# Masking the next image's magnitudes between the products of two spectra

## The chip, the core and the metric

The kernel runs on one core of a Trainium2 chip. The metric is the device time of one execution in microseconds (us); three runs of the kernel before took 8145.45, 8146.35 and 8161.42 us, median 8146.35. The engines of the core take their instructions in order and wait for each other through semaphores: TensorE (PE in the profile, PEld for its weight loads), VectorE (DVE), ScalarE (ACT), GpSimd (POOL) and SyncE (SP), the last two used for transfers here.

## The reference

Eight images of 192 channels of 128 x 128 pixels go through two layers, each added to its input. Layer 0 is a normalised attention over columns, layer 1 a block of Fourier transforms. The change lies in layer 1, in the part that mixes the channels of two spectra. `Fre` is a fractional Fourier transform of 16 channels, `fre` a real Fourier transform of 16 others:

```python
mag, pha = (jnp.abs(Fre), jnp.angle(Fre))
mag_out = _c1x1(_c3x3(mag * mask1, mag_s_w, mag_s_b) * mask1 + _c1x1(mag * mask2, mag_f_w, mag_f_b) * mask2, mag_w, mag_b)
pha_out = _c1x1(pha, pha_w, pha_b)
Fre_out = jax.lax.complex(mag_out * jnp.cos(pha_out), mag_out * jnp.sin(pha_out))
...
fm, fp = (jnp.abs(fre), jnp.angle(fre))
mo = _c1x1(fm, conv_1_w, conv_1_b)
po = _c1x1(fp, conv_1_w, conv_1_b)
x_1o = jnp.fft.irfft2(jax.lax.complex(mo * jnp.cos(po), mo * jnp.sin(po)), s=(H, W))
```

`mask1` is 1 in a window of 90 x 90 pixels in the middle, `mask2` is its complement. Magnitudes and angles are computed in the stage before, the inverse transforms in the stage behind.

## The kernel before

Layer 1 is three programs one after the other with a barrier between them: `forward`, `mix`, `inverse_and_project`. The stage in question is `mix` (from line 1426). It takes one image after the other, B = 8 in all. The 128 partitions hold 8 blocks of 16 rows times 16 channels, so a 1x1 convolution is one product with a block-diagonal 128 x 128 matrix. The first spectrum has 16 x 128 = 2048 elements per partition, the second 16 x 65 = 1040; each is worked in four pieces (512 and 260 columns).

For one image the engines do, each in the order of its own code:

- SyncE loads the angles `a0`, `a1` once TensorE is done with the last image's (`ang_done`), then the magnitudes `in1` with their edge rows in 22 transfers once VectorE's two masks of the image before are done (`masked`), then `g1`, the second spectrum's magnitudes.
- TensorE does eight angle products into two banks `mpA` (L1524), which ScalarE moves to `v` (L1566). Behind the wait for `masked` come four times nine products of the 3x3 convolution into `mpS` and one of the outside part into `mpG` (`spatial`, L1533 and L1535), the four products of the mixing weights into `mpM` (`outer`, L1540), and four products of the second spectrum's magnitudes into the same two banks `mpM` (L1550). Each product into `mpM` waits until VectorE has read the bank (`parts`).
- VectorE masks the magnitudes: `mh = in1 * msk` (L1585) and `mf = in1 - mh` (L1587). Then it reduces the angles `v` to one turn in five instructions (`u`, `v`, `r`, L1592 to L1600), waits for ScalarE's sine and cosine, joins the two parts of the magnitude (`combine`) and multiplies magnitude by cosine and sine (`polar_out`, L1626): `polar_out(0, j)` for the first spectrum, `polar_out(1, j)` for the second, four pieces of two products each. `mh` waits for the image's loads (`mag_in`) and until the convolution of the image before has read its masked input (`sg_done`).
- ScalarE computes `sn`, `|r|` and `cs` (L1570 to L1573). GpSimd stores the result `mixed` to memory (L1507) when all of an image's products are there.

`by_image` (line 25) writes a body out for the first image and puts the others into a loop; the order within an image is that of the code.

Of the kernel before, what the change touches and what calls it, by code (L numbers as in the profile page):

```python
# [17 lines left out]
def at_least(eng, sem, n):  # L18

    if not (isinstance(n, int) and n <= 0):  # L20
        eng.wait_ge(sem, n)
# [8 lines left out]
def by_image(eng, B, body, last=None):  # L30

    body(0, None)
    if B > 1:
        with eng.Fori(1, B) as b:
            body(b, b - 1)
    if last:
        last(B - 1)
# [1388 lines left out]
def mix(nc, ctx, B, mag, pha, m1, m2, blocks, bias, spec):  # L1426
# [41 lines left out]
    with nc.Block() as block:  # L1468

        @block.sync  # L1470
        def _(sp):
            for dst, src in ((wb, blocks), (bs, bias), (msk, m1), (mo, m2)):
                sp.dma_start(dst[:], src).then_inc(m_const, 16)
            sp.wait_ge(m_clear, 1)

            def body(b, before):

                at_least(sp, ang_done, b * NP_)
                sp.dma_start(a0[:], pick(pha[0], b).rearrange("q c r w -> (q c) (r w)")).then_inc(ang_in, 16)
                sp.dma_start(a1[:], pick(pha[1], b).rearrange("q c r w -> (q c) (r w)")).then_inc(ang_in, 16)  # L1480

                at_least(sp, masked, b * 2)
                src = pick(mag[0], b)
                for q in range(RB):
                    p = slice(q * FC, (q + 1) * FC)
                    sp.dma_start(in1[p, 1:RR + 1, 1:W + 1], src[q]).then_inc(mag_in, 16)

                    if q:
                        sp.dma_start(in1[p, 0:1, 1:W + 1], src[q - 1][:, RR - 1:RR, :]).then_inc(mag_in, 16)
                    if q < RB - 1:  # L1490
                        sp.dma_start(in1[p, RR + 1:RR + 2, 1:W + 1], src[q + 1][:, 0:1, :]).then_inc(mag_in, 16)

                at_least(sp, pm_done, b * NP_)
                sp.dma_start(g1[:], pick(mag[1], b).rearrange("q c r w -> (q c) (r w)")).then_inc(g1_in, 16)

            by_image(sp, B, body)
# [80 lines left out]
        @block.vector  # L1577
        def _(dve):
            dve.wait_ge(m_const, 64)

            def body(b, before):
                dve.wait_ge(mag_in, 16 * LOADS * (b + 1))

                at_least(dve, sg_done, 4 * b)
                dve.tensor_tensor(mh[:], in1[:], msk[:], ALU.mult).then_inc(masked, 1)  # L1585
                dve.wait_ge(masked, 2 * b + 1)
                dve.tensor_tensor(mf[:].rearrange("p (r w) -> p r w", r=RR), in1[:, 1:RR + 1, 1:W + 1],  # L1587
                                  mh[:, 1:RR + 1, 1:W + 1], ALU.subtract).then_inc(masked, 1)

                dve.wait_ge(ang_moved, (b + 1) * NP_)  # L1590
                at_least(dve, trig, b * TRIG)
                dve.tensor_scalar(u[:], v[:], 1 / (2 * PI), MAGIC, ALU.mult, ALU.add).then_inc(red, 1)  # L1592
                dve.wait_ge(red, b * RED + 1)
                dve.tensor_scalar(u[:], u[:], MAGIC, None, ALU.subtract).then_inc(red, 1)
                dve.wait_ge(red, b * RED + 2)
                dve.scalar_tensor_tensor(out=v[:], in0=u[:], scalar=-TURN_HI, in1=v[:], op0=ALU.mult, op1=ALU.add).then_inc(red, 1)
                dve.wait_ge(red, b * RED + 3)
                dve.scalar_tensor_tensor(out=r[:], in0=u[:], scalar=-TURN_LO, in1=v[:], op0=ALU.mult, op1=ALU.add).then_inc(red, 1)
                dve.wait_ge(red, b * RED + 4)
                dve.tensor_scalar(r[:], r[:], 3.1415925, -3.1415925, ALU.min, ALU.max).then_inc(red, 1)  # L1600

                def combine(j):
                    dve.wait_ge(sg_done, 4 * b + j + 1)

                    at_least(dve, pm_done, b * NP_ + max(j - 1, 0))
                    rows = slice(4 * j, 4 * j + 4)
                    win = slice(W0, W0 + WIN)
                    in_rows = lambda t, w: t.rearrange("p (r w) -> p r w", w=w)
                    dve.scalar_tensor_tensor(out=tw[:, j % 2], in0=in_rows(pS[j % 2][:, 0:4 * WIN], WIN), scalar=bs[:, 0:1],
                                             in1=msk[:, 4 * j + 1:4 * j + 5, W0 + 1:W0 + 1 + WIN], op0=ALU.add,  # L1610
                                             op1=ALU.mult).then_inc(tcomb, 1)
                    dve.scalar_tensor_tensor(out=ta[:, j % 2], in0=in_rows(pG[j % 2][:], W), scalar=bs[:, 1:2], in1=mo[:, rows, :],
                                             op0=ALU.add, op1=ALU.mult).then_inc(tcomb, 1)
                    dve.wait_ge(tcomb, b * 8 + 2 * j + 2)
                    dve.tensor_tensor(ta[:, j % 2, :, win], ta[:, j % 2, :, win], tw[:, j % 2], ALU.add).then_inc(t_ready, 1)

                def polar_out(k, j):
                    dve.wait_ge(pm_done, b * NP_ + 4 * k + j + 1)
                    if j == 0 and k == 0:
                        dve.wait_ge(trig, (b + 1) * TRIG)  # L1620

                        at_least(dve, spec_out, 16 * RB * b)
                    c = slice(AT[k] + j * PIECE[k], AT[k] + (j + 1) * PIECE[k])
                    rows = lambda t: t.rearrange("p (r w) -> p r w", r=4)
                    for part, t in enumerate((cs, sn)):
                        dve.scalar_tensor_tensor(out=out[:, 4 * j:4 * j + 4, part, k * W:k * W + FW[k]],  # L1626
                                                 in0=rows(pM[j % 2][:, 0:PIECE[k]]), scalar=bs[:, 2:3] if k == 0 else bs[:, 4:5],
                                                 in1=rows(t[:, c]), op0=ALU.add, op1=ALU.mult).then_inc(parts, 1)

                combine(0)  # L1630
                for j in range(4):
                    if j < 3:
                        combine(j + 1)
                    polar_out(0, j)
                for j in range(4):
                    polar_out(1, j)

            by_image(dve, B, body)


def steps(eng, B, body, last):
# [440 lines left out]
```

## Time and profile before

| | |
|---|---|
| median of three runs | 8146.35 us |
| profiled execution, its own time | 8151.74 us |
| its span, first to last instruction | 8150.2 us |
| TensorE / VectorE busy over the span | 7303.8 / 6970.8 us |
| granted TensorE clock, mean | 0.955 |
| `mix`, TensorE / VectorE busy, 6849 to 7253 us | 317.61 / 260.55 us |
| the same stretch, granted clock | 0.91 |

Most of the span is layer 0, in which VectorE and TensorE are both near 90% busy. The mixing stage lies between 6849 and 7253 us. Its eight images follow each other in turns of 43 to 45 us. A time in a row of the timeline is counted from the start of the span.

### The profile page before, as it was taken

Reading aid. Unit: us, or ns where it says so; the run is one execution under the profiler, and the core shown is the slowest. Engines: PE = TensorE matmul, PEld = TensorE weight load, DVE = VectorE, ACT = ScalarE, POOL = GpSimd, SP = SyncE. Lnnn points to the kernel's source line nnn. Section 1 sums busy time; section 2 is a strip of 40 time slices with the busy share of each in tenths; the row PEclk is TensorE's granted clock in tenths of the full one; section 3 lists DMA queues with packets and bytes.
Section 4 is the critical chain, followed back from the end, with each engine's and each line's share of the span. In section 5 each row is a group of like instructions: output and inputs, shape, how many; then the busy total and the mean of one; then the engine's idle time right before and its main releaser. Section 6 shows DMA issues by size and latency. Waiting matters only on the chain. (4 is left out here: it accounts for less than half of the span.)

```text
span 8150.2 us, 131006 instructions
## 1 busy us (share of the span) xinstructions
PE 7303.8 (90%) x47606; PEld 4417.0 (54%) x47606; DVE 6970.8 (86%) x6662; ACT 3479.7 (43%) x5666; POOL 504.4 (6%) x894
## 2 busy tenths in 40 slices
PE   5888999999999999999999999999988883878897
PEld 3555555555555555555555555555644442445554
DVE  6998999999999989999998999899727887745454
ACT  2444444444444444444444444444336562221111
POOL 0000000000000000000000000000001221001111
PEclk9999999999999999999999999999999996989998
DMA  4111232222232222222222322122266763549998
GB/s 111 56 53 52 82 90 87 73 78 90 63 94 82 90 70 86 83 79 85 78 86 66 99 76 81 58 72 72 74 188 184 185 166 80 149 125 316 317 325 304
DMA packets 476736, 938.92 MB, mean 115 GB/s; under 512 B 89181, under 2 KB 257550, under 8 KB 458382
## 3 DMA queue, kind: packets, MB, share of 16 engines
q1 hardware_dynamic: 406158, 674.72, 27.7%
q0 software_dynamic: 68480, 256.17, 10.3%
q8 instruction: 354, 5.80, 0.3%
q14 instruction: 208, 1.70, 0.1%
q10 hardware_dynamic: 1536, 0.53, 0.0%
HBM read 586.87 MB, written 277.09 MB: 106 GB/s over the span
## 5 line engine op out<-in xcount | busy, mean ns | idle before, releaser
L781 DVE SCALAR_TENSOR_TENSOR dwo<-y,wdw,dwo 128x1016 f32<-128x1016 f32 (+1 forms) x4096 | 4904.9, 1275 | 95.0 <-ACT dwo L574 95.0
L312 PE MATMUL py<-xA,wqA 128*128 128x512 f32 (+1 forms) x2720 | 1285.5, 595 | 66.9 <-ACT yn L602 27.2
L367 PEld LDWEIGHTS pV<-band,yv 128*128 128x128 f32 x9216 | 1206.0, 191 | 184.5 <-issue 134.0
L367 PE MATMUL pV<-band,yv 128*128 128x192 f32 (+2 forms) x9216 | 1239.8, 294 | 29.2 <-ACT vT L606 27.1
L564 ACT ACTIVATE y<-py 128x512 f32<-128x512 f32 (+1 forms) x1088 | 565.2, 570 | 1037.3 <-PE py L318 1037.1
L318 PE MATMUL py<-xB,wqB 64*128 64x512 f32 (+2 forms) x2720 | 761.8, 622 | 0.0
L312 PEld LDWEIGHTS py<-xA,wqA 128*128 128x128 f32 x2720 | 467.8, 194 | 501.4 <-issue 398.2
L340 PE MATMUL pS<-dwo 64*128 64x128 f32 x8192 | 580.4, 296 | 167.4 <-DVE dwo L781 167.4
L656 ACT ACTIVATE sq<-dwo 128x1024 f32<-128x1024 f32 x512 | 540.1, 1055 | 359.9 <-DVE dwo L781 186.2
L340 PEld LDWEIGHTS pS<-dwo 64*128 64x128 f32 x8192 | 531.9, 205 | 293.8 <-DVE dwo L781 256.5
L574 ACT ACTIVATE dwo<-y,wdw 128x1024 f32<-128x1024 f32 x512 | 558.9, 1145 | 0.0
L382 PEld LDWEIGHTS pO<-aT,vT 128*48 128x48 f32 x7520 | 395.0, 124 | 270.3 <-issue 259.7
L382 PE MATMUL pO<-aT,vT 128*48 128x128 f32 x7520 | 514.5, 280 | 11.5 <-ACT o L620 5.6
L611 ACT ACTIVATE vT<-pV 128x512 f32<-128x512 f32 x256 | 153.0, 597 | 839.1 <-PE pV L367 839.1
L1934 DVE TENSOR_TENSOR pxA<-pp,pxA 128x512 f32<-128x512 f32 x256 | 174.2, 689 | 364.0 <-PE pp L1850 363.9
L1850 PE MATMUL pp<-ct,w2s 96*128 96x512 f32 x768 | 387.4, 644 | 105.5 <-DMA ct<-cat 99.4
L318 PEld LDWEIGHTS py<-xB,wqB 64*128 64x128 f32 x2720 | 218.9, 188 | 481.4 <-issue 477.6
L392 PE MATMUL pP<-o,wp 128*128 128x512 f32 x960 | 446.2, 606 | 0.0
L288 POOL DMA_DIRECT2D sA<-x_in x112 | 63.8, 569 | 4786.3 <-DVE bn L766 4786.3
L348 PE MATMUL pV<-eye,dwo 128*128 128x128 f32 x2048 | 341.0, 290 | 2.9 <-ACT vT L606 2.9
L348 PEld LDWEIGHTS pV<-eye,dwo 128*128 128x128 f32 x2048 | 218.2, 142 | 228.8 <-issue 209.0
L326 PE MATMUL pS<-sq,qkmask 128*32 128x256 f32 x4096 | 329.9, 394 | 7.7 <-ACT sq L656 7.7
(212 smaller groups left out, 7560.4 us busy)
## 6 DMA issues: line engine op xcount, KB each, us to landing
rA<-x_in SPq DMA_DIRECT2D x138, 512.0 KB, 4.4
x<-rA SPq DMA_DIRECT2D x128, 512.0 KB, 2.9
fxA<-x SPq DMA_DIRECT2D x128, 512.0 KB, 4.1
pxA<-x SPq DMA_DIRECT2D x64, 1024.0 KB, 10.1
out<-pxA POOLq DMA_DIRECT2D x64, 1024.0 KB, 9.1
yv<-yn SPq DMA_DIRECT2D x2016, 32.0 KB, 1.9
xA<-x_in SPq DMA_DIRECT2D x112, 512.0 KB, 3.9
sA<-x_in POOLq DMA_DIRECT2D x112, 512.0 KB, 3.9
```

Source lines behind the costliest of these rows:

```text
L312: pe.matmul(py[m][:, 0:k * W], wqA[:, t * 128:t * 128 + 128], xA[s][:, (r0 - first) * W:(r0 - first + k) * W], start=True, stop=False)
L318: pe.matmul(py[m][:, 0:k * W], wqB[half, t * 128:t * 128 + 128], xB[s][half, c:c + k * W], start=False, stop=True).then_inc(y_done, 1)
L340: pe.matmul(pS[a][:, u * W:(u + 1) * W], dwo[64 * a:64 * a + 64, tq, r, :], dwo[64 * a:64 * a + 64, tk, r, :], start=(first and r == 0), s ...
L348: mm = pe.transpose(pV[:, r * 128:(r + 1) * 128], dwo[:, UNITS[u][0], 4 * h + r, :], eye[:])
L367: mm = pe.matmul(pV[:, at:at + part.stop - part.start], block[:, dw:dw + W], band[:, n, dw, part], start=(c == 0 and dw == 0 and part.stop ...
L382: mm = pe.matmul(out[64 * a:64 * a + HC, r * W:(r + 1) * W], vT[:, R * i + 4 * j + r, 2 * p + a, :], aT[:, 2 * p + a, :], start=True, stop ...
L392: mm = pe.matmul(pP[(3 * i + j) % 2][:], wp[:, p, 0:CA], src[:, p, j * 512:(j + 1) * 512], start=(p == 0), stop=(p == 1))
L564: act.activation(y[:, t, r0:r0 + k, :], py[n % 2][:, 0:k * W], ACT.Copy).then_inc(y_moved, 1)
L574: act.activation(dwo[:, t], y[:, t, 1:R + 1, :], ACT.Copy, scale=wdw[:, t, 4:5]).then_inc(centre, 1)
L656: act.activation(sq[:], dwo[:, UNITS[u][k]].rearrange("p r w -> p (r w)"), ACT.Square).then_inc(sq_ready, 1)
L781: dve.scalar_tensor_tensor(out=out, in0=y[:, t, dh:dh + R, lo + dw - 1:hi + dw - 1], scalar=wdw[:, t, 3 * dh + dw:3 * dh + dw + 1], in1=ou ...
L1850: pe.matmul(ps[(PIECES * i + k) % BANKS][:], w[:, q, :], ct[:, s, j * 512:(j + 1) * 512], start=True, stop=True).then_inc(done, 1)
```

## The change

The two masks of an image become a function `mask(b)` of their own. The first image's masks are issued ahead of everything, as before. Those of each further image are issued in the image before it, between the products of its first spectrum (`polar_out(0, j)`) and those of its second (`polar_out(1, j)`). The loop now covers the images from the second to the last but one, and the last image, which has no successor, is written out behind it. The waits and the instructions themselves are the same, and nothing changes in the code of the other engines.

```diff
@@ -1578,7 +1578,7 @@
         def _(dve):
             dve.wait_ge(m_const, 64)
 
-            def body(b, before):
+            def mask(b):
                 dve.wait_ge(mag_in, 16 * LOADS * (b + 1))
 
                 at_least(dve, sg_done, 4 * b)
@@ -1587,6 +1587,7 @@
                 dve.tensor_tensor(mf[:].rearrange("p (r w) -> p r w", r=RR), in1[:, 1:RR + 1, 1:W + 1],
                                   mh[:, 1:RR + 1, 1:W + 1], ALU.subtract).then_inc(masked, 1)
 
+            def body(b, nxt):
                 dve.wait_ge(ang_moved, (b + 1) * NP_)
                 at_least(dve, trig, b * TRIG)
                 dve.tensor_scalar(u[:], v[:], 1 / (2 * PI), MAGIC, ALU.mult, ALU.add).then_inc(red, 1)
@@ -1632,10 +1633,18 @@
                     if j < 3:
                         combine(j + 1)
                     polar_out(0, j)
+                if nxt is not None:
+                    mask(nxt)
                 for j in range(4):
                     polar_out(1, j)
 
-            by_image(dve, B, body)
+            mask(0)
+            body(0, 1 if B > 1 else None)
+            if B > 2:
+                with dve.Fori(1, B - 1) as b:
+                    body(b, b + 1)
+            if B > 1:
+                body(B - 1, None)
```

VectorE at the start of the loop's body, before: the masks `mh` and `mf` stand ahead of `u`, the first instruction of the angle reduction.

```order
L34 UNCONDITIONAL_BRANCH
L34 ISA
L21 REGISTER_ALU [waits mag_in]
L1585 TENSOR_TENSOR mh<-in,msk 128x2340 [waits sg_done]
L1586 ISA
L1587 TENSOR_TENSOR mf<-in,mh 128x2048 [waits masked]
L1590 REGISTER_ALU
L21 REGISTER_ALU [waits ang_moved]
L1592 TENSOR_SCALAR u<-v 128x3088 [waits trig]
```

The same place now (line numbers are those of the changed kernel):

```order
L1644 UNCONDITIONAL_BRANCH
L1644 ISA
L21 REGISTER_ALU [waits ang_moved]
L1593 TENSOR_SCALAR u<-v 128x3088 [waits trig]
L1594 ISA
L1595 TENSOR_SCALAR u<-u 128x3088 [waits red]
```

The body of an image begins with the reduction of the angles. VectorE between the two spectra's products in the loop, before (`128x4x128` is a piece of the first spectrum, `128x4x65` one of the second):

```order
L1626 SCALAR_TENSOR_TENSOR mixed<-mpM,bs,cs 128x4x128 [waits pm_done]
L1626 SCALAR_TENSOR_TENSOR mixed<-mpM,bs,sn 128x4x128
L1618 REGISTER_ALU
L1626 SCALAR_TENSOR_TENSOR mixed<-mpM,bs,cs 128x4x65 [waits pm_done]
L1626 SCALAR_TENSOR_TENSOR mixed<-mpM,bs,sn 128x4x65
```

And now:

```order
L1627 SCALAR_TENSOR_TENSOR mixed<-mpM,bs,cs 128x4x128 [waits pm_done]
L1627 SCALAR_TENSOR_TENSOR mixed<-mpM,bs,sn 128x4x128
L1582 ISA
L21 REGISTER_ALU [waits mag_in]
L1585 TENSOR_TENSOR mh<-in,msk 128x2340 [waits sg_done]
L1586 ISA
L1587 TENSOR_TENSOR mf<-in,mh 128x2048 [waits masked]
L1619 REGISTER_ALU
L1627 SCALAR_TENSOR_TENSOR mixed<-mpM,bs,cs 128x4x65 [waits pm_done]
L1627 SCALAR_TENSOR_TENSOR mixed<-mpM,bs,sn 128x4x65
```

The masks, now those of the next image, stand between the last product of the first spectrum and the first product of the second, with their two waits.

## Rows read from the trace of the kernel before

**Rows 1.** The head of the profile's page.

```profile
span 8150.2 us, 131006 instructions
```

**Rows 2.** Waits, 6850 to 7260 us: waiter, awaited; total us, times, longest us.

```profile
DVE u L1592 <- ACT v L1566: 9.6, 7, 1.4
...
PEld mpM L1550 <- DVE mixed L1626: 23.9, 31, 1.1
...
PE mpS L1533 <- DVE mf L1587: 5.8, 1, 5.8
```

**Rows 3.** Timeline, one turn: start, us, engine, line, instructions [idle before <-releaser].

```profile
7000.40 0.48 DVE L1626 SCALAR_TENSOR_TENSOR mixed<-mpM,bs,cs 128x260 f32<-128x260 f32 x1
...
7000.53 1.50 PE L1550 MATMUL mpM<-g,wb 128*128 128x260 f32 x4 [0.68 <-DVE mixed L1626]
...
7001.33 0.30 PEld L1550 LDWEIGHTS mpM<-g,wb 128*128 128x128 f32 x2 [0.50 <-DVE mixed L1626]
...
7002.22 0.71 PE L1550 MATMUL mpM<-g,wb 128*128 128x260 f32 x2 [0.18 <-DVE mixed L1626]
...
7002.78 4.51 PE L1524 MATMUL mpA<-a,wb 128*128 128x512 f32 x10
...
7003.77 2.58 DVE L1585 TENSOR_TENSOR mh<-in,msk 128x2340 f32<-128x2340 f32 x1
...
7006.38 2.29 DVE L1587 TENSOR_TENSOR mf<-in,mh 128x2048 f32<-128x2048 f32 x1
...
7009.25 1.38 PE L1533 MATMUL mpS<-mh,wb 128*128 128x360 f32 x4
7009.45 0.48 ACT L1566 ACTIVATE v<-mpA,bs 128x260 f32<-128x260 f32 x1 [0.36 <-PE mpA L1524]
...
7010.05 1.77 DVE L1592 TENSOR_SCALAR u<-v 128x3088 f32<-128x3088 f32 x1 [1.38 <-ACT v L1566]
```

**Rows 4.** Timeline, the first image of the stage.

```profile
6864.45 5.81 PE L1524 MATMUL mpA<-a,wb 128*128 128x512 f32 x10 [95.19 <-DMA a<-pha]
...
6872.61 0.48 ACT L1566 ACTIVATE v<-mpA,bs 128x260 f32<-128x260 f32 x1 [0.36 <-PE mpA L1524]
...
6873.39 2.60 DVE L1585 TENSOR_TENSOR mh<-in,msk 128x2340 f32<-128x2340 f32 x1 [39.12 <-DMA in<-mag]
...
6878.23 1.76 DVE L1592 TENSOR_SCALAR u<-v 128x3088 f32<-128x3088 f32 x1
...
6878.38 8.78 PE L1533 MATMUL mpS<-mh,wb 128*128 128x360 f32 x18 [5.80 <-DVE mf L1587]
```

**Rows 5.** Windows of TensorE: length, busy us (instructions), granted clock, DMA share, GB/s.

```profile
6874.00:6874.50 0.50, 0.00 (x0) 0.83 0.72 156
...
6884.00:6884.50 0.50, 0.50 (x2) 0.50 0.01 3
6884.50:6885.00 0.50, 0.50 (x3) 0.93 0.47 140
...
6980.00:6981.00 1.00, 1.00 (x3) 0.57 0.86 303
...
7173.00:7174.00 1.00, 0.18 (x1) 1.00 0.00 1
```

**Rows 6.** Timeline: two turns' first masks, and their first outer products.

```profile
6916.49 2.59 DVE L1585 TENSOR_TENSOR mh<-in,msk 128x2340 f32<-128x2340 f32 x1
...
6936.73 1.12 PE L1540 MATMUL mpM<-ta,wb 128*128 128x512 f32 x2 [2.04 <-DVE ta L1615]
...
6959.21 2.58 DVE L1585 TENSOR_TENSOR mh<-in,msk 128x2340 f32<-128x2340 f32 x1
...
6979.60 1.57 PE L1540 MATMUL mpM<-ta,wb 128*128 128x512 f32 x2 [2.03 <-DVE ta L1615]
```

**Rows 7.** Timeline, the turn before the last image: its last load, its T.

```profile
7171.54 0.46 SPq L1489 DMA_DIRECT2D in<-mag  x1
...
7176.80 0.48 DVE L1626 SCALAR_TENSOR_TENSOR mixed<-mpM,bs,cs 128x260 f32<-128x260 f32 x1
```

## The prediction

> **What bounds the kernel now.** The change touches only the mixing stage, so I first looked for the stage in the timeline: the first mask starts 6873.39 us into the span [rows 4], and the next-to-last image's second spectrum is reached at 7176.80 [rows 7], so eight images fill about 350 us of 8150.2 [rows 1], and seven turns from one image to the next are all that the change can act on. The second view is the list of waits in this stage [rows 2]. The reader is to see three things there: TensorE waited for the masks (mf) once in eight images; VectorE waited for ScalarE's v before u in seven turns, 1.4 us at the longest; and the weight loads of the second spectrum's products waited 31 times for VectorE's products. The third view is one turn in order of time [rows 3]. I call T the start of VectorE's first product of the second spectrum (7000.40). From there the chain runs:
>
> - TensorE's products of the second spectrum are in pairs of banks, so the third waits for VectorE's first pair at T (its weight load at 7001.33 waited 0.50 us for it) and the fourth, at 7002.22, for the second pair;
> - TensorE takes its work in order, so the next image's angle products start only behind the fourth, at 7002.78, and their last piece leaves ScalarE at 7009.45 + 0.48 = 7009.93;
> - VectorE's u starts at 7010.05. The argument reduction, the two sines and everything up to the next T hang on u.
>
> So T to u takes 9.65 us, and nothing in it is the masks: they run from 7003.77 to 7006.38 + 2.29 = 7008.67, beside the angle products, and VectorE is then idle for 1.38 us more until v is there. The products of the 3x3 convolution (mpS) begin at 7009.25 with no wait, directly behind the angle products. The masks are hidden at their old place.
>
> **The change part by part.** Seven of the eight pairs of masks go from in front of u to in front of the second spectrum's products, that is to T. The first image keeps its own at the old place, the last image has none to do for a successor. No instruction of computation is added or removed; the third copy of the image's code (the last image stands outside the loop now) I cost at nothing, since VectorE is idle before u anyway; without that cover it would be a single stall and not one per turn.
>
> *What leaves the old place:* 4.9 us of VectorE time that lay under the angle products. Worth 0: u waits for v, not for the masks.
>
> *What comes to T:* the pair of masks. Its price where another instruction follows at once is shown by the first image: mh starts at 6873.39, u at 6878.23, so 4.84 us [rows 4]. At T this has no cover. Behind the masks in VectorE's queue stand the eight products of the second spectrum; the third and fourth matmul of that spectrum wait for the first four of these, and the angle products stand behind those matmuls. The whole chain of T to u therefore follows unchanged, 4.84 us later: 4.84 + 9.65 = 14.49 us. From u to the next T nothing is altered. Seven turns: 7 x 4.84 = 33.9 us.
>
> *The masks' own waits.* They need the loads of the next image at T, 3.4 us earlier than now. In the tightest turn the last load was issued at 7171.54, between 7173 and 7174 the transfers had run dry (1 GB/s), and T was 7176.80 [rows 5, 7]: some 2.8 us of margin. SyncE's order of loads starts from the end of the angle products, which moves with the chain, so the margin stays; cost 0, and each us that it is overdrawn is a us per turn. The other condition, that the image's convolution has been done, holds since the last first-spectrum product needs it. The early release of the input buffer does not start loads sooner, since in SyncE's order they stand behind those that wait for the angle products.
>
> *The clock.* TensorE now rests between the second and the third product of the second spectrum: from about T + 0.9 (the middle of the row at 7000.53, which holds the second and the third) to T + 4.84 + 0.93 = T + 5.8, some 4.9 us, where it waited 0.50 [rows 3]. What such rests do is shown at two places. In the first image TensorE rested 5.80 us for the masks [rows 4], and the granted clock went from 1.00 to 0.50 (from 2.4 to 1.2 GHz) in the half-microsecond at 6874.0 and came back after 6884.5 [rows 5]. Before the first product of the outer weights (L1540) it rests 2.04 us in every turn: in the turn at 6936.73 the clock stayed up, in that at 6979.60 it fell [rows 5, 6]; of the seven such rests, four fell. A rest of 4.9 us is nearer to 5.80 than to 2.04, so I take a fall in all seven turns. Its price on this chain: the angle products that began at half clock took from 6864.45 to 6872.61 + 0.48 = 6873.09, 8.64 us [rows 4]; those at full clock 7009.93 - 7002.78 = 7.15 [rows 3]. That is 1.5 us, times 7 = 10.4. The ends: 0, if the clock stays up or comes back in time, and, by the longest half-clock stretch under work, 6878.38 to 6884.5 = 6.1 us, of which half is lost, 3.06 x 7 = 21.4. I stay at 1.5, as it was measured on the very products concerned.
>
> The Trainium skill, page TensorE: Matmul & The Clock Gate, section on HAM oscillation, says that a wait inside a loop that lets the clock fall makes the work behind it start at half clock at every pass. By that rule all seven turns pay, 10.4 us; by the share of the outer rests, four in seven, it would be 6.0 us and the sum 39.9. The outer rests agree with the rule only in part.
>
> *The outer rests' falls.* A fall there makes a turn longer: 7003.77 - 6959.21 = 44.56 with it, 6959.21 - 6916.49 = 42.72 without [rows 3, 6], 1.84 us. Four now; none would give back 7.4 us, all seven would cost 5.5 more. The new turn has another length, so which ones fall can change; no reason for a side, I take 0.
>
> **Sum:** 33.9 + 10.4 + 0 = 44.3 us. Ends: 33.9 - 7.4 = 26.5 and 33.9 + 21.4 + 5.5 = 60.8. The profiled execution took 8151.74 us (its span and 1.54 around it), so 8196.0 for the same execution; the median of the three runs shown, 8146.35, lies 5.4 lower, so the forecast is 8190.7, with ends 8172.9 and 8207.2.
>
> **Rivals.** *The clock stays up in the new rest.* For it: three of the seven outer rests did no harm, and a short product stands in front of the rest. Against: the rest is over twice as long as those. Then only the masks count: 33.9, 8180.2 us. Chance 0.20.
>
> *TensorE gains what VectorE loses.* The convolution products need the masks; if each image's start were held as the first image's was, masks that are ready early would save up to 5.80 us in each of seven turns, 40.6 us, 8105.8. It decides where the masks end later than the angle products. For it: the 5.80 us of the first image. Against: the wait stands in the list once, and the masks at 7008.67 end before TensorE gets free at 7009.25. Chance 0.04.
>
> *Another loop has the slack.* If loads set the turn, not the chain over u, the masks would slip into time that is lost anyway, and the time stays at 8146. For it: VectorE is idle for some of each turn. Against: the loads are in before T, and VectorE's idle times end with results of the same chain. Chance 0.06.
>
> **How the numbers follow.** Forecast 0.70, the rivals 0.20, 0.04 and 0.06. The first rival's 8180 lies between the ends, so a range of 8173 to 8207 leaves out the last two and the tails. A difference under 0.2%, 16 us, can't be told from none here: slower 0.90, same 0.06, faster 0.04.
>
> **What would show it.** In the changed profile mh follows the last product of the first spectrum at once in seven turns and the products of the second start 4.84 us later; the third product on L1550 waits about 4.9 us for VectorE instead of 0.50; the idle time before u is over 6 us instead of 1.38; the masks no longer lie beside v; the turn is 48 to 51 us. The clock term holds if the granted clock is at 0.50 when the angle products begin, and they take over 8 us. It is wrong if mh waits for loads at T, if the idle time before u stays at 1.4 us, or if the stage's turns keep their 42.7 to 44.6 us.

## The result, and the profile after

The changed kernel takes 8192.83 us (median of five runs, 8184.49 to 8200.5) against 8146.35 (five runs, 8143.54 to 8161.42): ratio 1.0055, 95% interval 1.0043 to 1.0067. It is slower by 46.5 us; 44.3 had been worked out. The profiled execution took 8184.49 us.

| | before | after |
|---|---|---|
| median | 8146.35 us | 8192.83 us |
| span of the profiled execution | 8150.2 us | 8182.9 us |
| TensorE / VectorE busy over the span | 7303.8 / 6970.8 us | 7308.8 / 6970.3 us |
| mixing stage, first mask to end of VectorE's last product | 349.69 us | 399.15 us |
| VectorE busy in `mix` | 260.55 us | 260.55 us |
| granted clock in `mix` | 0.91 (6849 to 7253 us) | 0.86 (6844 to 7297 us) |

VectorE does the same 260.55 us of work in the stage, which has become 49.5 us longer; the span beside [rows 1] is 8182.9 us. The waits of the changed kernel, 6830 to 7300 us (waiter, awaited; total us, times, longest us), beside [rows 2]:

```profile
PEld mpM L1550 <- DVE mixed L1627: 55.6, 31, 5.3
DVE u L1593 <- ACT v L1566: 52.5, 7, 7.8
...
PE mpM L1550 <- DVE mixed L1627: 40.2, 17, 4.9
DVE mh L1585 <- DMA in<-mag: 39.3, 1, 39.3
...
PE mpS L1533 <- DVE mf L1587: 7.0, 1, 7.0
```

The weight loads of the second spectrum's products waited 31 times, as before, but 55.6 us instead of 23.9, and VectorE now waits 52.5 us in seven turns ahead of `u` where it waited 9.6. TensorE waited for the masks once, as before, and the masks waited for loads only in the first image: neither side of the moved step gained or lost anything there. One turn of the changed kernel in order of time (start, us, engine, line, instructions, in brackets the idle time before and what released it), beside [rows 3]:

```profile
7007.22 2.58 DVE L1585 TENSOR_TENSOR mh<-in,msk 128x2340 f32<-128x2340 f32 x1
...
7007.36 0.71 PE L1550 MATMUL mpM<-g,wb 128*128 128x260 f32 x2 [0.67 <-DVE mixed L1627]
...
7009.84 2.29 DVE L1587 TENSOR_TENSOR mf<-in,mh 128x2048 f32<-128x2048 f32 x1
...
7012.05 0.48 DVE L1627 SCALAR_TENSOR_TENSOR mixed<-mpM,bs,cs 128x260 f32<-128x260 f32 x1
...
7012.98 2.10 PE L1550 MATMUL mpM<-g,wb 128*128 128x260 f32 x4 [4.91 <-DVE mixed L1627]
...
7014.87 5.96 PE L1524 MATMUL mpA<-a,wb 128*128 128x512 f32 x10
...
7023.19 0.48 ACT L1566 ACTIVATE v<-mpA,bs 128x260 f32<-128x260 f32 x1 [0.36 <-PE mpA L1524]
...
7023.79 1.77 DVE L1593 TENSOR_SCALAR u<-v 128x3088 f32<-128x3088 f32 x1 [7.79 <-ACT v L1566]
```

T is 7007.22, the first instruction behind the last product of the first spectrum. The masks put the first product of the second spectrum at 7012.05, 4.83 us later; TensorE's third product there (with the fourth in one row, x4) waits 4.91 us; the angle products begin at 7014.87, and `u` at T + 16.57 where it stood at T + 9.65. The granted clock in the same turn (length, TensorE busy us, instructions, granted clock, DMA share, GB/s), beside [rows 5]:

```profile
7010.00:7011.00 1.00, 0.00 (x0) 1.00 0.00 0
7011.00:7012.00 1.00, 0.00 (x0) 0.77 0.00 0
7012.00:7013.00 1.00, 0.02 (x1) 0.50 0.00 0
...
7017.00:7018.00 1.00, 1.00 (x2) 0.50 0.97 344
7018.00:7019.00 1.00, 1.00 (x3) 0.82 0.97 120
```

In the rest it falls from 1.00 (2.4 GHz) to 0.50 (1.2 GHz), and it is back only after 7018. Two turns' rests ahead of the outer products, beside [rows 6]:

```profile
6936.69 1.12 PE L1540 MATMUL mpM<-ta,wb 128*128 128x512 f32 x2 [2.05 <-DVE ta L1616]
...
7037.85 1.12 PE L1540 MATMUL mpM<-ta,wb 128*128 128x512 f32 x2 [2.04 <-DVE ta L1616]
```

These rests are as long as before. Behind the first the clock stayed up; behind the second it fell to 0.50 in the microsecond from 7039.

All turns together, each cut at T, at the first product of the second spectrum (P) and at `u`:

| sum over | before, us | after, us | difference |
|---|---|---|---|
| T to P, seven turns | 0 | 33.81 | +33.8 |
| P to `u`, seven turns | 67.57 | 80.23 | +12.7 |
| `u` to next T, eight images | 273.83 | 276.82 | +3.0 |

The masks cost 4.82 to 4.84 us in every turn. P to `u` was 9.55 to 9.70 us and is 10.52 in the first turn and 11.45 to 11.75 in the others. `u` to T takes 33.17 us where the clock stays up behind the outer rest and 34.86 where it falls; of the seven rests from the second image on, four fell before and six now.

The sum, 49.5 us, is the growth of the stage, and the span grew by only 32.7: the first mask came 5.5 us earlier (6867.85 instead of 6873.39), and what follows the stage took 915.9 us instead of 927.1. That last part took from 919 to 941 us in the profiled executions of the other kernels below, in no order with their form, so I take it for scatter. The medians' difference of 46.5 is the better measure of the whole and the sum over turns that of the change.

### The profile page after: what moved, and what is told of

The parts are those of the page before. It is cut to its first block and busy times, and to the rows that moved or that the text cites. A ratio compares the mean times of both kernels' runs of the same rounds, so it can differ in the third digit from the quotient of the medians.

```text
span 8182.9 us, 130984 instructions
## 1 busy us (share of the span) xinstructions
PE 7308.8 (89%) x47606; PEld 4424.4 (54%) x47606; DVE 6970.3 (85%) x6662; ACT 3480.5 (43%) x5666; POOL 504.6 (6%) x894
## 3 DMA queue, kind: packets, MB, share of 16 engines
q14 instruction: 210, 1.71, 0.1%
```

## The experiments

Theory A is that of the prediction: the price arises since the third and fourth products of the second spectrum, and behind them on TensorE the next image's angle products, hang on VectorE's first four products of that spectrum. The other theories are named in the expectations. Each of these kernels is the changed one with the edit shown, unless the text says that it starts from the kernel before or has the masks at their old place. The runs were made in two groups, beside which the kernel before took 8135.11 us (first four kernels, 24 runs) and 8130.43 us (last four, 11 runs). The mixing stage is measured as in the table above, from the start of the first `mh` on.

**Where in the second spectrum the masks stand.** The masks were moved one piece later, and two:

```diff
-                if nxt is not None:
-                    mask(nxt)
                 for j in range(4):
                     polar_out(1, j)
+                    if nxt is not None and j == 0:
+                        mask(nxt)
```

> The changed kernel with the next image's masks one piece later: behind the first piece of the second spectrum (polar_out(1, 0)), ahead of the other three. Theory A (the hinge is TensorE's order: the next image's angle products stand behind the fourth product of the second spectrum, and that one waits for VectorE's second piece): the third product is released early now, but the fourth still stands behind the masks, so the whole 4.84 us stays in the chain and TensorE still rests some 5 us; the stage from the first mask to the last product 395 to 400 us, as in the changed kernel (399.1), time about 8190. Theory B (what costs is the number of products of the image that come behind the masks): six instead of eight of them are delayed, so about a quarter of the loss comes back, 8181.

Measured: 8182.91 us, ratio 1.0063 (1.0047 to 1.0080), stage 401.07 us, T to `u` 16.27 to 16.51. A turn behind the first piece (columns as in the turn above):

```profile
6950.48 0.48 DVE L1627 SCALAR_TENSOR_TENSOR mixed<-mpM,bs,cs 128x260 f32<-128x260 f32 x1
...
6951.42 1.24 PE L1550 MATMUL mpM<-g,wb 128*128 128x260 f32 x2 [4.92 <-DVE mixed L1627]
...
6952.45 6.03 PE L1524 MATMUL mpA<-a,wb 128*128 128x512 f32 x10
...
6961.37 1.77 DVE L1593 TENSOR_SCALAR u<-v 128x3088 f32<-128x3088 f32 x1 [7.79 <-ACT v L1566]
```

The wait of 4.92 us is still there, now ahead of the fourth product alone, and `u` waits 7.79 us as in the changed kernel. The absolute time alone would not decide between the forecasts, which start from the median before of 8146; but against the 8135.11 of the kernel before in the same group it is 47.8 us more, and the stage has not shrunk: theory A.

The same edit with `j == 1`, behind the second piece:

> The changed kernel with the masks behind the second piece (polar_out(1, 1)): the two pieces that TensorE's third and fourth product wait for are now ahead of the masks, the last two pieces behind them. Theory A: the angle products start at T + 2.4 as before the change, VectorE needs 1.65 + 4.84 + 1.65 = 8.2 us from T, still less than the 9.65 us until v is there, so the masks are hidden again; stage 350 us (343 to 354, by how many outer rests let the clock fall), time about 8146, no difference from before. Theory B: half of the products are still delayed, about 8169. Theory C (the masks wait for their loads or the third copy of the code costs, wherever they stand in the image before): about 8190.

Measured: 8137.14 us, ratio 1.0004 (0.9995 to 1.0014), stage 350.70 us.

```profile
6990.20 0.48 DVE L1627 SCALAR_TENSOR_TENSOR mixed<-mpM,bs,cs 128x260 f32<-128x260 f32 x1
...
6991.88 2.58 DVE L1585 TENSOR_TENSOR mh<-in,msk 128x2340 f32<-128x2340 f32 x1
...
6992.02 0.71 PE L1550 MATMUL mpM<-g,wb 128*128 128x260 f32 x2 [0.18 <-DVE mixed L1627]
...
6992.58 4.51 PE L1524 MATMUL mpA<-a,wb 128*128 128x512 f32 x10
...
6999.86 1.77 DVE L1593 TENSOR_SCALAR u<-v 128x3088 f32<-128x3088 f32 x1 [1.48 <-ACT v L1566]
```

The fourth product waits 0.18 us again, the angle products run at full clock beside the masks, and `u` stands 9.66 us behind T (6990.20). The whole price turns on this one place: in front of the second pair of VectorE's products it is all there, behind it it is gone.

**The clock, by itself.** TensorE's rest was filled with five products into `mpG` that nobody reads:

```diff
                 for j in range(4):
+                    if j == 2:
+                        for _ in range(5):
+                            pe.matmul(pG[0][:], wb[:, M1, :], wb[:, 0:4, :], start=True, stop=True)
                     at_least(pe, parts, b * PARTS + 2 * (4 + j) - 2)
```

> The changed kernel, and TensorE does five products of constants into a free bank (512 columns each, about 4.3 us at full clock) between the second and the third product of the second spectrum, in the rest that the masks make there; what they compute is never read. If the half clock behind the rest is what the term of 10.4 us in the prediction stands for (12 us by the trace of the changed kernel), the granted clock stays at 1.00 there, the angle products take 7.1 us and not 8.8, T to u is 14.5 us and not 16.5, stage about 387 us, time about 8180. If the clock has no part in it, the time stays at 8192 and the stage at 399.

Measured: 8164.02 us, ratio 1.0039 (1.0024 to 1.0054), stage 380.46 us, T to `u` 14.29 to 14.44.

```profile
6995.55 2.58 DVE L1588 TENSOR_TENSOR mh<-in,msk 128x2340 f32<-128x2340 f32 x1
...
6996.23 4.45 PE L1551 MATMUL mpG<-wb 128*128 128x512 f32 x10
...
7001.31 1.50 PE L1553 MATMUL mpM<-g,wb 128*128 128x260 f32 x4 [0.63 <-DVE mixed L1630]
...
7002.71 4.51 PE L1524 MATMUL mpA<-a,wb 128*128 128x512 f32 x10
...
7009.99 1.77 DVE L1596 TENSOR_SCALAR u<-v 128x3088 f32<-128x3088 f32 x1 [6.26 <-ACT v L1569]
```

The granted clock from 6868 to 7250 us, nearly its whole stage (the line of windows is as above; in the changed kernel it was 0.90 from 6864 to 7270):

```profile
6868.00:7250.00 382.00, 334.81 (x956) 0.99 0.48 116
```

With the fillers the same products take 1.50 and 4.51 us, and `u` follows at T + 14.4: 4.84 of the masks and the chain of before. So what the changed kernel's T to `u` has beyond 14.4 us comes from the clock that falls in TensorE's rest. The stage came out below what A had expected, because A had left the outer rests out: of seven, six still 2.04 us long and the last 1.95, only one now made a turn longer. `u` to T sums to 267.6 us, 6.2 less than before and 9.2 less than in the changed kernel. Against that stand some 4 us of the last image's own fillers, which no masks cover.

**The order on TensorE.** If the angle products of the next image stand ahead of the second spectrum's, nothing that makes `u` waits for VectorE's products any more:

```diff
+            def angles(b):
                 pe.wait_ge(ang_in, 32 * (b + 1))
...
                     outer(j)
+                if nxt is not None:
+                    angles(nxt)
                 pe.wait_ge(g1_in, 16 * (b + 1))
                 for j in range(4):
```

> The changed kernel (masks ahead of the second spectrum's products on VectorE), and TensorE does the next image's eight angle products ahead of the four products of the second spectrum instead of behind them. Theory A: nothing that VectorE does behind the masks holds the angle products any more; v is there by T + 6, and u follows VectorE's own work, masks 4.84 and products 3.4, at T + 8.2 instead of 9.65 before the change: seven turns 1.4 us shorter than before, stage about 340 us (336 to 347), time about 8137. Theory B or C: the masks at this place still cost, 8170 to 8192.

Measured: 8128.93 us, ratio 0.9992 (0.9982 to 1.0002), stage 344.82 us.

```profile
6984.80 2.58 DVE L1594 TENSOR_TENSOR mh<-in,msk 128x2340 f32<-128x2340 f32 x1
...
6990.29 0.49 DVE L1636 SCALAR_TENSOR_TENSOR mixed<-mpM,bs,cs 128x260 f32<-128x260 f32 x1 [0.58 <-PE mpM L1553]
...
6993.57 1.76 DVE L1602 TENSOR_SCALAR u<-v 128x3088 f32<-128x3088 f32 x1
...
7018.14 0.76 DVE L1636 SCALAR_TENSOR_TENSOR mixed<-mpM,bs,cs 128x512 f32<-128x512 f32 x1 [8.93 <-DMA spec<-mixed]
```

T to `u` is 8.75 to 8.77 us in six turns and VectorE does not wait for `v` at all; A had 8.2, and the 0.58 that are missing are a wait for the first product of the second spectrum, now behind the angle products. So the stage lies inside A's range, but 4.8 us above its 340. A new wait stands in the list of waits of this kernel, in the place of one in the list before:

```profile
DVE mixed L1626 <- ACT cs L1573: 38.6, 8, 5.1
```

```profile
DVE mixed L1636 <- DMA spec<-mixed: 60.7, 7, 10.7
```

VectorE's first product of an image may not overwrite `mixed` before the last image's result is stored. In this turn the stores go out from 6994.37 on while SyncE issues the next image's magnitudes from 6994.84 on, and VectorE has to wait 8.93 us; that the loads are what delays the stores is argued, not shown. Most of this wait costs nothing, since VectorE waited up to 5.1 us for `cs` there before and later for TensorE: of the seven images behind the first, six have an `u` to T of 33.02 to 33.18 or of 34.83 to 34.85 us, as before. Only where the wait was longest, 10.7 us, `u` to T is 36.10 and the T to `u` behind it 9.53. The 4.8 us lie in T to `u`: seven times 0.58, and 0.76 more in that turn. The time can't be told from that of the kernel before.

The same order on TensorE with the masks at their old place, ahead of `u`:

> The kernel before (masks at their old place on VectorE, ahead of u) with TensorE's order of the run angles_ahead: the next image's angle products ahead of the four products of the second spectrum. Theory A (each engine's order decides by what stands behind a wait): now VectorE has nothing to do while the angle products run; its second-spectrum products can start only behind them, near T + 5.5, end at T + 9, and the masks come after them, so u starts at T + 13.7 instead of 9.65: seven turns 4 us longer than before, stage about 378 us (370 to 385). Rival (the order on TensorE is better by itself, wherever the masks stand): stage 340 to 350 us.

Measured: 8164.6 us (one run), stage 377.84 us.

```profile
7001.73 0.49 DVE L1635 SCALAR_TENSOR_TENSOR mixed<-mpM,bs,cs 128x260 f32<-128x260 f32 x1 [5.41 <-PE mpM L1553]
...
7005.01 2.59 DVE L1594 TENSOR_TENSOR mh<-in,msk 128x2340 f32<-128x2340 f32 x1
...
7009.84 1.76 DVE L1601 TENSOR_SCALAR u<-v 128x3088 f32<-128x3088 f32 x1
```

VectorE first waits 5.41 us for the second spectrum's product behind the angle products, and then the masks stand directly ahead of `u` without cover. So neither order is good by itself: masks early and angle products early give 344.8 us, either one alone 399.1 or 377.8.

**How much of VectorE's time each place takes.** One more masking product of 128 x 2048, whose result is overwritten unread, was put ahead of the masks, in the kernel before and in the changed one:

```diff
                 at_least(dve, sg_done, 4 * b)
+                dve.tensor_tensor(mf[:].rearrange("p (r w) -> p r w", r=RR), in1[:, 1:RR + 1, 1:W + 1],
+                                  msk[:, 1:RR + 1, 1:W + 1], ALU.mult)
                 dve.tensor_tensor(mh[:], in1[:], msk[:], ALU.mult).then_inc(masked, 1)
```

At the old place:

> The kernel before with one more masking product of 128x2048 ahead of the two masks at the old place (its result is overwritten unread), about 2.25 us of VectorE. Theory A: the old place has 1.38 us to spare in each turn, so 0.87 us of the 2.25 show in seven turns, and the whole of it in the first image: 350 + 6.1 + 2.3 = 358 us for the stage (plus or minus 4 for the outer rests). Rival (VectorE's work at the old place is on the path): 8 x 2.25 = 18, 368 us.

Measured: 8136.25 us (one run), stage 349.27 us and 2.21 more for the extra product of the first image, which stands ahead of its `mh`; T to `u` 10.39 to 10.40 (9.65 before). In the turn shown, and in the list of waits:

```profile
7046.51 1.76 DVE L1594 TENSOR_SCALAR u<-v 128x3088 f32<-128x3088 f32 x1
...
7046.72 5.73 PE L1533 MATMUL mpS<-mh,wb 128*128 128x360 f32 x18 [1.59 <-DVE mf L1589]
...
7060.56 1.12 PE L1540 MATMUL mpM<-ta,wb 128*128 128x512 f32 x2 [0.92 <-DVE ta L1617]
```

```profile
PE mpM L1540 <- DVE ta L1617: 11.7, 11, 1.1
```

Of 2.2 us of extra work 0.74 reach `u`: the slack of 1.38 us of [rows 3] is real. But with the first image's extra product the stage came to 351.5 us where 358 had been expected, and the seven turns in sum did not grow at all. The convolution's products now begin behind `u` and not 0.80 us ahead of it, TensorE reaches the outer products later, and its rest there is 1.1 us at most instead of 2.04. Behind these rests the clock did not fall any more. It fell elsewhere, in four of the seven turns, behind the new rest of some 1.6 us ahead of the convolution; in the turn below it was at 0.50 from 7091.0 us on, and the first piece took 7.42 us instead of 5.73:

```profile
7090.28 7.42 PE L1533 MATMUL mpS<-mh,wb 128*128 128x360 f32 x18 [1.56 <-DVE mf L1589]
```

A fall there costs the turn only 0.51 us (`u` to T 33.67, not 33.16), as it takes up the 0.92 us that TensorE waits ahead of the outer product otherwise. So `u` to T sums to 268.2 us, 5.6 less than before, and pays for the 5.2 us more of T to `u`.

At the new place:

> The changed kernel with the same extra masking product of about 2.25 us ahead of its masks. Theory A: the new place has nothing to spare, so the whole of it shows in each of seven turns and in the first image: 399 + 8 x 2.25 = 417 us for the stage (413 to 421). Rival (part of the loss is a fixed price of the new place, like a wait for loads, under which more work could hide): under 408 us.

Measured: 8219.3 us (one run), stage 409.63 us and 2.21 more for the first image's extra product; T to P 7.03 to 7.04 in all seven turns.

```profile
7012.45 2.28 DVE L1585 TENSOR_TENSOR mf<-in,msk 128x2048 f32<-128x2048 f32 x1
...
7019.48 0.48 DVE L1629 SCALAR_TENSOR_TENSOR mixed<-mpM,bs,cs 128x260 f32<-128x260 f32 x1
...
7020.41 2.10 PE L1550 MATMUL mpM<-g,wb 128*128 128x260 f32 x4 [7.12 <-DVE mixed L1629]
...
7022.30 5.04 PE L1524 MATMUL mpA<-a,wb 128*128 128x512 f32 x10
...
7030.12 1.77 DVE L1595 TENSOR_SCALAR u<-v 128x3088 f32<-128x3088 f32 x1 [6.69 <-ACT v L1566]
```

Here the whole 2.20 us reach P in every turn, 15.4 together. With the first image's the stage grew by only 12.7, to 411.8, and missed its forecast from below: P to `u` is 3.1 us less in sum (here 10.64 in place of 11.74), as the clock came back earlier within the angle products (5.04 us, not 5.96), and `u` to T 1.9 less. The slope of the place is as A said; the terms of the clock are not fixed per turn. The time of this single run grew by more than the stage; 941 us of its span lie behind the stage, the most of all.

**All the causes together.** Masks at the new place, angle products ahead with the first two products of the second spectrum between them, two unread products in the outer rest, and SyncE's loads held until the products of the image two before are done:

```diff
+                        if q == 6 and inside is not None:
+                            inside()
                         at_least(pe, ang_moved, n + q - 1)
...
+                    if j == 0 and not (isinstance(b, int) and b == 0):
+                        at_least(pe, parts, b * PARTS - 2)
+                        for _ in range(2):
+                            pe.matmul(pM[0][:], wb[:, M1, :], wb[:, 0:4, :], start=True, stop=True)
                     outer(j)
...
                 at_least(sp, ang_done, b * NP_)
+                at_least(sp, parts, (b - 1) * PARTS)
```

> What the runs so far point to, in one kernel: the masks as in the changed kernel; TensorE's angle products ahead of the second spectrum's as in angles_ahead, but with the first two of those put in front of the last two angle pieces, so that VectorE finds them ready behind the masks; SyncE's loads start only when the image's products are all there, so that they don't run ahead of the result's stores (in angles_ahead VectorE waited up to 10.7 us for these); and TensorE fills its outer rest of 2.04 us with two products of constants, so that the clock does not fall there. Theory A: T to u 8.2 us, no falls, no wait for stores: turns of 41.5 to 42 us, stage 334 to 340 us, time about 12 us below before. If the loads now come too late for the masks, or the stores still hold VectorE, the turns stay at 43 to 46 and the stage at 345 to 355.

Measured: 8106.76 us (8103.94 to 8132.26), ratio 0.9974 (0.9963 to 0.9985), stage 334.42 us. It leaves no part of the computation out and is faster than the kernel before by 23.7 us, where the changed kernel was 46.5 slower.

```profile
7032.18 2.59 DVE L1617 TENSOR_TENSOR mh<-in,msk 128x2340 f32<-128x2340 f32 x1
...
7037.01 0.48 DVE L1659 SCALAR_TENSOR_TENSOR mixed<-mpM,bs,cs 128x260 f32<-128x260 f32 x1
...
7040.28 1.76 DVE L1625 TENSOR_SCALAR u<-v 128x3088 f32<-128x3088 f32 x1
...
7052.06 1.88 PE L1558 MATMUL mpM<-wb 128*128 128x512 f32 x4
...
7054.25 1.12 PE L1549 MATMUL mpM<-ta,wb 128*128 128x512 f32 x2 [0.32 <-DVE ta L1648]
```

```profile
DVE mixed L1659 <- DMA spec<-mixed: 62.6, 7, 10.0
```

T to `u` is 8.10 us, P no longer waits for TensorE, and the outer rest is 0.32 us. Of the 15.3 us that the stage gained over before, 10.9 come from T to `u` and 4.4 from `u` to T. The wait for the stores is as long as in the kernel with the angle products ahead, so holding SyncE's loads at that count did not remove it. Its cost can be read off all the same: behind waits of 7.64 to 8.56 us `u` to T is 33.02 to 33.09 us (three turns), behind those of 9.10 to 9.98 it is 33.55 to 34.42 (four turns), together some 3.4 us above the others. That is an estimate; a version without the wait was not run. What each of the four parts gives by itself was not run. The median gained 8 us more than the stage, which I can't place; its profiled execution of 8124.41 us was itself among the slower of the seven.

## Why the prediction came out as it did, point by point

- *The masks are hidden at the old place.* Shown: more work there reached `u` with 0.74 of 2.2 us in each turn and the turns in sum with none; moved behind the second piece, the masks cost nothing either.
- *They have no cover at T, 4.84 us in each of seven turns.* 33.8 us measured for 33.9, and the chain named for it holds: the price is gone as soon as the masks stand behind VectorE's second pair of products.
- *The masks' own waits cost nothing.* So it was: the list has one wait for loads, the first image's.
- *The clock, 10.4 us.* The mechanism was right, the size was not: 12.7. The term priced the angle products alone, by the first image's 8.64 us. In the turn shown they took 7023.67 - 7014.87 = 8.80, and the third and fourth product of the second spectrum in front of them also ran at half clock: P to the angle products took 2.82 us, where T to them took 2.38 [rows 3]. Together 2.09 us in that turn, 1.8 in the mean of the seven. The filled rest shows that it is the clock: 1.50 and 4.51 us again, T to `u` 14.4.
- *By the rule of the Trainium skill all seven turns pay.* All seven rests let the clock fall, so the Trainium skill (TensorE: Matmul & The Clock Gate, HAM oscillation) agrees with the trace there: each pass of the loop began its work at half clock (a granted clock of 0.50 behind all seven rests). The outer rests of 2.04 us agree only in part, as before.
- *The outer rests, 0.* This step missed: six fell instead of four, +3.0 us (two falls, less 0.3 us in the first image), inside the bounds of -7.4 to +5.5 that had been set. A fall costs 34.86 - 33.17 = 1.69 us on `u` to T, a little less than the 1.84 taken from whole turns. The experiments gave from none (more work at the old place) to seven falls (masks behind the first piece) for these rests, so 0 was no more than a value inside what can happen.
- *The sum.* The stage grew by 49.5 us where 44.3 had been worked out, both misses in the same direction; the medians' 46.5 hides part of it under the scatter of the rest of the program, so that the time came nearer to the forecast than the terms did is luck. Turns are 49.75 to 51.41 us, just over the 48 to 51 that was named.
- *The rivals.* The clock did not stay up in the new rest in any turn. TensorE gained nothing from early masks: it waited for them once before and once now. No other loop had the slack. Early masks shortened the stage only where the angle products too were moved, and there through `u`, not through a wait of TensorE for the masks.

## What to carry to other kernels

Before an instruction is moved on an engine that works in order, list what stands behind its new place and which engine waits for that; idle time at the old place says nothing of the new one. Here two instructions of 4.84 us cost all of it in front of one pair of short products and nothing behind it. Where two engines' orders hang on each other, the move can need both: masks early or angle products early each lost 28 to 49 us of the stage, together they gained 5, too little to show in the time.

## What the runs showed of the hardware that was not expected

- Rests of TensorE of 2.04 us ahead of the outer products made the turn 1.69 us longer in four of seven turns before, in six after the change, and in one where the longer rest was filled. Shortened to 1.1 us or less, none did; but rests of 1.56 to 1.71 us ahead of the convolution, with more work at the old place, let the clock fall in four of seven turns. Which ones do it was not settled, and their lengths do not tell: of three rests of 1.58 to 1.59 us it stayed up in all, of two others of 1.59 it fell in both.
- A longer rest was not dearer: with 7.12 us instead of 4.91, P to `u` took 10.55 to 11.75 us in place of 10.52 to 11.75, and less in the mean (11.03 for 11.46), as the clock rose earlier within the angle products.
- More work on VectorE at the old place (2.2 us in each of seven turns) left the stage from the first `mh` on at 349.3 us against 349.7, since it shortened the outer rests of TensorE, and the falls that came ahead of the convolution in their place cost a turn 0.51 us and not 1.69.
- The stores of a result held VectorE for up to 10.7 us where the next image's loads went out beside them; no wait for them stood between the images before. Waits up to 8.9 us were covered by waits that VectorE had there anyway; the longer ones made the turn longer.
